# Two-layer transformer block on one core: score matmuls narrowed from 128 to 64 rows of the array, with two score streams in opposite halves

## The chip, the cores and the metric

The kernel runs on one core of one Trainium2 chip. The metric is the device time of one execution in microseconds (us); lower is better. Below, PE is TensorE, DVE is VectorE, ACT is ScalarE and POOL is GpSimd.

## The reference

Two pre-norm layers over x of shape (2, 512, 256). Layer 0 is rotary attention (16 heads of 16) and a mixture of 16 experts with one shared expert; layer 1 is causal attention and a gated FFN of width 704. Only the attentions are touched by the change:

```python
# layer 0; layer 1 has no rotary part, and masks scores above the diagonal
q = heads(x @ Wq.T + bq); k = heads(x @ Wk.T + bk); v = heads(x @ Wv.T + bv)
q = q * cos + rotate_half(q) * sin
k = k * cos + rotate_half(k) * sin
attn = softmax(einsum('bhqd,bhkd->bhqk', q, k) * D ** -0.5)
out = einsum('bhqk,bhkd->bhqd', attn, v)
x = x + out.reshape(B, S, E) @ Wo.T + bo
```

## The kernel before, in words

Everything is in one function, `two_layers`, with a hand-written instruction order for each engine and semaphores between them. Each layer's attention works through 8 groups; a group is one batch row and 4 heads over 512 positions. `attention(layer)` calls `attention_step` for c = -2 to 7, and a step overlaps three groups: group c+2 is projected and stacked (`has_a`), group c+1 gets its row maxima (`has_b`), and group c gets its transposed scores, exponentials and weighted values (`has_c`). Seven steps of each layer (c = 0 to 6) have both score streams; six of them (c = 0 to 5) have all three parts. One step runs over u = 0 to 15, in this order on PE:

- `scores(u)` (L370): one matmul of 512 keys (in layer 1, 128 to 512, by the causal limit) into bank 0 or 1. DVE takes its row maximum (`reduce`, L700; in layer 1 a masking operation, L708). Two banks, so `scores(u)` waits for the maximum of u-2 (`s1_reduced`).
- `scores_t(u)` (L382): the transposed scores, q streaming against k, into bank 2 or 3. ACT takes the exponential (L1044). `scores_t(u)` waits for the exponential of u-2 (`exp_done`).
- between them, at fixed u: `project` (L283 to L285, six matmuls of 192 columns each, at u = 0, 1, 3, 4), `turn` (L355, four transposes of a stack; at u = 1, 2, 5, 11 and two of them at 14), `turn_output` (L459, at u = 5), and `values` (L396, at u = 2 and three more places, `VALUES_AT`), which multiplies 128 positions by a 32-column block for each of four heads, each into its own 32 PSUM partitions, in two passes each.

How the operands lie: `QS` and `KS` hold, for every head, a slot of 64 columns with the high and low parts of q or k and, in q's, the row maximum that `split_max` puts in. A `turn` of two heads' slots gives 128 partitions: head 2p in rows 0 to 63, head 2p+1 in rows 64 to 127. `QT` keeps both heads of a pair together, so `QT[:, h // 2]` has 128 rows. `KT` has one 128-row plane for each of the four heads; only its own 64 rows are written (`take_kT` on ACT, two copies of 64 rows for each pair, L1016), and the other 64 stay zero from two memsets of POOL at the start (L1175). So the matmul runs over 128 rows, and the zeros cancel the neighbouring head:

```python
mm = pe.matmul(PS[:, bank, 0:keys], QT[s1][:, h // 2, qt * P:(qt + 1) * P],
               KT[s1][:, h, 0:keys], start=True, stop=True)
```

`kT_taken` counts the four copies of a group. The step is closed by DVE's `take_qT` (L693, the copy of q's turn at u = 14), on which the next step's first `scores` waits.

Of the kernel before, what the change touches and what calls it, by code (L numbers as in the profile page):

```python
# [67 lines left out]
def two_layers(nc, x, wqkv, bqkv, wo, bo, rope, mask, ident_in, router_w, router_b, ties, stream_w,  # L68
               stream_scale, down_scale, out):
    with ExitStack() as ctx:  # L70
        def sb(name, shape, dt=F32):
            return ctx.enter_context(nc.sbuf_tensor(name, shape, dt))
# [26 lines left out]
        QT = [sb(f"qT{s}", [P, 2, SEQ], F32R) for s in range(2)]  # L99
        KT = [sb(f"kT{s}", [P, HPG, SEQ], F32R) for s in range(2)]  # L100
        VS = [sb(f"v_stack{s}", [P, TPB, HPG, 32]) for s in range(2)]
# [98 lines left out]
        def in_layer(c, d):  # L200
            return 0 <= c + d < GROUPS


# [76 lines left out]
        def _(pe):  # L280
# [42 lines left out]
            def attention_step(layer, m, c):  # L323
# [36 lines left out]
                def scores(u):  # L360
                    g, h, qt = m + 1, u // TPB, u % TPB
                    keys = P * (qt + 1) if layer else SEQ
                    if u in (0, 8):
                        pe.wait_ge(qT_taken, 2 * g + u // 8 + 1)
                    if u % TPB == 0:
                        pe.wait_ge(kT_taken, 4 * g + h + 1)

                    need(pe, s1_reduced, 16 * g + u - 1)
                    bank = BANK_S1[u % 2]
                    mm = pe.matmul(PS[:, bank, 0:keys], QT[s1][:, h // 2, qt * P:(qt + 1) * P],  # L370
                                   KT[s1][:, h, 0:keys], start=True, stop=True)
                    mm.then_inc(s1_ready, 1)

                def scores_t(u):
                    kt, h = u // HPG, u % HPG
                    q0 = P * kt if layer else 0
                    if u in (0, 2):
                        pe.wait_ge(mT_taken, 2 * m + 1 + u // 2)

                    need(pe, exp_done, 16 * m + u - 1)  # L380
                    bank = BANK_S2[u % 2]
                    mm = pe.matmul(PS[:, bank, q0:SEQ], KT[s0][:, h, kt * P:(kt + 1) * P],  # L382
                                   QT[s0][:, h // 2, q0:SEQ], start=True, stop=True)
                    mm.then_inc(s2_ready, 1)
# [16 lines left out]
                for u in range(4 * TPB):  # L401
# [16 lines left out]
                    if has_b and u == 2:  # L418
                        need(pe, ident_r_ready, 1)
                        pe.wait_ge(kT_taken, 4 * m + 6)  # L420
                        turn(QS[s1], 1, BANK_T[1], qT_ready)
# [13 lines left out]
                    if has_a and u == F67[layer]:  # L435
                        pe.wait_ge(stack_lo, 3 * m + 9)
                        if has_b:
                            pe.wait_ge(kT_taken, 4 * m + 8)
                        turn(QS[s0], 0, BANK_T[0], qT_ready)
                        need(pe, ctx_done, m)  # L440
                        turn(KS[s0], 0, BANK_T[1], kT_ready)
# [142 lines left out]
        def _(dve):  # L584
# [57 lines left out]
            def attention_step(layer, m, c):  # L642
# [52 lines left out]
                def reduce(u):  # L695
                    g, h, qt = m + 1, u // TPB, u % TPB
                    keys = P * (qt + 1) if layer else SEQ
# [286 lines left out]
        def _(act):  # L984
# [16 lines left out]
            def attention_step(layer, m, c):  # L1001
                s0, s1 = c % 2, (c + 1) % 2
                has_c, has_b, has_a, has_o = (in_layer(c, d) for d in (0, 1, 2, -1))

                def take_kT(g, s, h):

                    p = h // 2
                    act.wait_ge(kT_ready, 2 * g + p + 1)
                    if h == 0:

                        need(act, s2_ready, 16 * g - 18)
                        need(act, zeroed, 1)
                    if h == 2:
                        need(act, s2_ready, 16 * g - 16)
                    rows = slice(64 * (h % 2), 64 * (h % 2) + 64)
                    act.copy(KT[s][rows, h, :], PS[rows, BANK_T[1 - p], :]).then_inc(kT_taken, 1)  # L1016

# [29 lines left out]
                for u in range(4 * TPB):  # L1047
                    if has_c:
                        exponentials(u)
                    if has_c and u == 1:  # L1050
                        take_mT(m, s0, 1)
                    if has_o and u == 3:
                        take_output(m - 1)
                    if has_b and u in (5, 6):
                        take_kT(m + 1, s1, u - 3)
                    if has_a and u in SPLIT_AT[layer]:
                        split_hi(SPLIT_AT[layer].index(u))
                    if has_b and u == 12:
                        take_mT(m + 1, s1, 0)
                    if layer == 0 and u == 10 and c in (GROUPS - 2, GROUPS - 1):  # L1060

                        split_expert(0, c - GROUPS + 2)
                    if has_a and u - F67[layer] in (0, 1):
                        take_kT(m + 2, s0, u - F67[layer])
                if c == -2:
# [104 lines left out]
        def _(pool):  # L1170
            own = Steps(pool_self)
            for s in range(2):
                own.done(pool.memset(QS[s][:, :, :].bitcast(F32), 0.0))
                own.done(pool.memset(KS[s][:, :, :].bitcast(F32), 0.0))
                own.done(pool.memset(KT[s][:, :, :].bitcast(F32), 0.0))  # L1175
                own.done(pool.memset(VS[s][:, :, :, :], 0.0))
# [192 lines left out]
```

## Time and profile before

| what | us |
|---|---|
| median of the three runs shown | 584.07 |
| those runs, lowest to highest | 581.49 to 584.25 |
| span of the profiled execution, first to last instruction | 584.0 |
| PE busy, weight loads (PEld) busy | 529.1, 400.8 |
| DVE, ACT, POOL busy | 377.6, 302.2, 207.3 |
| `scores` matmuls L370, 256 of them | 107.2 |
| `scores_t` matmuls L382, 256 of them | 96.0 |

The profiled execution has no time of its own beside its span; its 584.0 stands 0.07 under the median. A PE row's time is how long one matmul takes from start to end, and neighbours overlap, so what a matmul occupies is read from the distance of two starts. PEld is the weight load that goes ahead of a matmul. The shape behind a PE row (128\*128, 128\*32) is rows by columns of the array, and the next is rows by streamed columns.

### The profile page before, as it was taken

Reading aid. Unit: us, or ns where it says so; the run is one execution under the profiler, and the core shown is the slowest. Engines: PE = TensorE matmul, PEld = TensorE weight load, DVE = VectorE, ACT = ScalarE, POOL = GpSimd, SP = SyncE. Lnnn points to the kernel's source line nnn. Section 1 sums busy time; section 2 is a strip of 40 time slices with the busy share of each in tenths; the row PEclk is TensorE's granted clock in tenths of the full one; section 3 lists DMA queues with packets and bytes.
Section 4 is the critical chain, followed back from the end, with each engine's and each line's share of the span. In section 5 each row is a group of like instructions: output and inputs, shape, how many; then the busy total and the mean of one; then the engine's idle time right before and its main releaser. Section 6 shows DMA issues by size and latency. Waiting matters only on the chain.

```text
span 584.0 us, 9966 instructions
## 1 busy us (share of the span) xinstructions
PE 529.1 (91%) x3332; PEld 400.8 (69%) x3332; DVE 377.6 (65%) x956; ACT 302.2 (52%) x561; POOL 207.3 (35%) x241
## 2 busy tenths in 40 slices
PE   6789999999998786799999999789999997778995
PEld 6766665666544565688888888677777764467885
DVE  5687777777763679755555547777777778482214
ACT  4228777877876152233433334347777776425331
POOL 5044322443412013536544657012333333304443
PEclk9979999999999798899999999989999999889999
DMA  7200000000010000111011111000000000001002
GB/s 245 106 17 0 2 1 1 1 1 29 1 36 29 27 1 27 28 56 54 27 54 54 47 35 54 1 1 1 3 1 2 1 2 1 1 1 27 28 1 72
DMA packets 7240, 15.70 MB, mean 27 GB/s; under 512 B 1312, under 2 KB 2976, under 8 KB 7200
## 3 DMA queue, kind: packets, MB, share of 16 engines
q1 hardware_dynamic: 7200, 15.18, 8.2%
q8 instruction: 23, 0.38, 0.3%
q14 instruction: 17, 0.14, 0.1%
HBM read 14.13 MB, written 1.05 MB: 26 GB/s over the span
## 4 chain that ended last, share of the span: by engine, by line
PE 73%; DVE 15%; ACT 5%; issue 4%; DVEq 0%; POOL 0%
PE psum L283 13%; PE psum L285 12%; PE psum L284 12%; PE psum L370 11%; PE psum L396 9%; PE psum L382 8%; PE psum L355 5%; DVE maxes L700 2%; PE psum L459 1%; ACT probsT L1044 1%; PE psum L291 1%; DVE normed L609 1%; DVE xT_lo L618 1%; DVE masked_scores L708 1%; ACT xT_hi L994 1%
## 5 line engine op out<-in xcount | busy, mean ns | idle before, releaser
L1044 ACT ACTIVATE probsT<-psum 128x512 f32<-128x512 f32 (+3 forms) x256 | 127.5, 520 | 60.9 <-PE psum L382 59.5
L370 PE MATMUL psum<-kT,qT 128*128 128x512 f32 (+3 forms) x256 | 107.2, 423 | 5.9 <-DVE maxes L700 1.9
L1257 POOL TENSOR_TENSOR h_lo<-probsT,h_hi 128x512 fp32r<-128x512 f32 x46 | 59.7, 1297 | 137.6 <-ACT h_hi L1109 137.6
L700 DVE TENSOR_REDUCE maxes<-psum 128x1 f32<-128x512 f32 x128 | 85.6, 686 | 31.9 <-PE psum L370 30.5
L382 PE MATMUL psum<-qT,kT 128*128 128x512 f32 (+3 forms) x256 | 96.0, 385 | 3.1 <-ACT probsT L1044 2.5
L370 PEld LDWEIGHTS psum<-kT,qT 128*128 128x128 f32 x256 | 49.1, 192 | 45.6 <-DVE maxes L700 26.8
L283 PE MATMUL psum<-xT_hi,we_hi 128*128 128x512 f32 x184 | 75.2, 409 | 3.6 <-ACT xT_hi L994 3.2
L708 DVE CUSTOM_DVE_ANT_0 masked_scores<-psum,causal_mask 128x128 f32<-128x128 f32 (+3 forms) x128 | 60.5, 487 | 24.3 <-PE psum L370 23.2
L284 PE MATMUL psum<-xT_lo,we_hi 128*128 128x512 f32 x184 | 74.2, 404 | 0.0
L285 PE MATMUL psum<-xT_hi,we_lo 128*128 128x512 f32 x184 | 73.9, 402 | 0.0
L382 PEld LDWEIGHTS psum<-qT,kT 128*128 128x128 f32 x256 | 48.6, 191 | 24.7 <-ACT probsT L1044 10.8
L283 PE MATMUL psum<-we_hi,h_hi 128*128 128x256 f32 x184 | 53.3, 290 | 9.6 <-DVE resid L901 5.2
L886 DVE TENSOR_TENSOR probsT<-psum,probsT 128x512 f32<-128x512 f32 x34 | 23.5, 690 | 56.1 <-ACT probsT L1101 56.0
L396 PE MATMUL psum<-probsT,v_stack 128*32 128x512 f32 (+3 forms) x512 | 58.2, 527 | 1.5 <-ACT probsT L1044 0.9
L1109 ACT CAST h_hi<-probsT 128x512 fp32r<-128x512 f32 x46 | 28.6, 621 | 56.9 <-DVE probsT L886 37.1
L904 DVE SCALAR_TENSOR_TENSOR resid<-psum,route_c,resid 128x256 f32<-128x256 f32 x128 | 52.8, 474 | 0.0
L284 PE MATMUL psum<-we_lo,h_hi 128*128 128x256 f32 x184 | 52.7, 286 | 0.0
L285 PE MATMUL psum<-we_hi,h_lo 128*128 128x256 f32 x184 | 52.7, 286 | 0.0
L1192 POOL TENSOR_TENSOR we_lo<-stage_w,we_hi 128x768 fp32r<-128x768 f32 x23 | 43.4, 1889 | 24.4 <-ACT we_hi L1090 24.4
L1016 ACT CAST kT<-psum 64x512 fp32r<-64x512 f32 x64 | 37.0, 578 | 25.4 <-PE psum L355 24.4
L1101 ACT ACTIVATE probsT<-psum 128x512 f32<-128x512 f32 x34 | 20.3, 597 | 48.7 <-PE psum L285 48.7
L283 PEld LDWEIGHTS psum<-we_hi,h_hi 128*128 128x128 f32 x184 | 35.4, 192 | 13.1 <-DVE resid L901 4.3
(144 smaller groups left out, 999.7 us busy)
## 6 DMA issues: line engine op xcount, KB each, us to landing
stage_w<-in_stream_w SPq DMA_DIRECT2D x23, 384.0 KB, 3.1
stage_qkv<-in_wqkv SPq DMA_DIRECT2D x2, 768.0 KB, 6.9
resid<-in_x SPq DMA_DIRECT2D x2, 512.0 KB, 5.2
out<-resid SPq DMA_DIRECT2D x8, 128.0 KB, 2.0
b_qkv<-in_bqkv SPq DMA_DIRECT2D x2, 384.0 KB, 5.5
stage_wo<-in_wo SPq DMA_DIRECT2D x2, 256.0 KB, 5.6
b_o<-in_bo SPq DMA_DIRECT2D x2, 128.0 KB, 5.7
rope_tables<-in_rope SPq DMA_DIRECT2D x1, 256.0 KB, 8.7
```

The costliest lines, as they stand in the source:

```text
L283: pe.matmul(dst, left[0], right[0], start=start, stop=False, skip_group_check=skip)
L284: pe.matmul(dst, left[0], right[1], start=False, stop=False, skip_group_check=skip)
L285: return pe.matmul(dst, left[1], right[0], start=False, stop=stop, skip_group_check=skip)
L370: mm = pe.matmul(PS[:, bank, 0:keys], QT[s1][:, h // 2, qt * P:(qt + 1) * P], KT[s1][:, h, 0:keys], start=True, stop=True)
L382: mm = pe.matmul(PS[:, bank, q0:SEQ], KT[s0][:, h, kt * P:(kt + 1) * P], QT[s0][:, h // 2, q0:SEQ], start=True, stop=True)
L396: mm = pe.matmul(PS[32 * h:32 * h + 32, BANK_O, q0:SEQ], VS[s0][:, kt, h, :], PT[:, (4 * kt + h) % NRING, q0:SEQ], start=(kt == 0), stop=( ...
L700: dve.tensor_reduce(MX[s1][:, h, qt:qt + 1], PS[:, BANK_S1[u % 2], 0:keys], AX.X, ALU.max).then_inc(s1_reduced, 1)
L708: dve.tensor_tensor_reduce(out=masked[:, u % 2, 0:keys], in0=PS[:, BANK_S1[u % 2], 0:keys], in1=MASK[:, SEQ - keys:SEQ], scale=1.0, scalar ...
L904: ins = dve.scalar_tensor_tensor(X[:, tile, :], y, w, X[:, tile, :], ALU.mult, ALU.add)
L1044: act.activation(PT[:, u % NRING, q0:SEQ], PS[:, BANK_S2[u % 2], q0:SEQ], ACT.Exp, scale=SCALE).then_inc(exp_done, 1)
L1192: pool.tensor_tensor(WE[c % 4][1][:, :], stage_w[c % 2][:, :], WE[c % 4][0][:, :].bitcast(F32), ALU.subtract).then_inc(we_lo, 1)
L1257: pool.tensor_tensor(H[1][:, :], HF[half], H[0][:, :].bitcast(F32), ALU.subtract).then_inc(h_lo, 1)
```

## The change

`scores` and `scores_t` read only the 64 rows of their own head. `KT` shrinks from four planes to two, is filled by one 128-row copy for each pair instead of two of 64 rows, and needs no zeros. `scores` walks the heads in another order, 1, 0, 1, 0, ... and then 3, 2, 3, 2, ... (`max_head`), while `scores_t` keeps 0, 1, 2, 3, so that `scores(u)` and `scores_t(u)` use opposite halves; query tiles then go 0, 0, 1, 1, 2, 2, 3, 3. The number of matmuls and their order by kind stay.

```diff
--- before.py
+++ after.py
@@ -97,7 +97,7 @@
         QS = [sb(f"q_stack{s}", [P, TPB * HPG, SLOT], F32R) for s in range(2)]
         KS = [sb(f"k_stack{s}", [P, TPB * HPG, SLOT], F32R) for s in range(2)]
         QT = [sb(f"qT{s}", [P, 2, SEQ], F32R) for s in range(2)]
-        KT = [sb(f"kT{s}", [P, HPG, SEQ], F32R) for s in range(2)]
+        KT = [sb(f"kT{s}", [P, 2, SEQ], F32R) for s in range(2)]
         VS = [sb(f"v_stack{s}", [P, TPB, HPG, 32]) for s in range(2)]
         NRING = 8
         PT = sb("probsT", [P, NRING, SEQ])
@@ -199,6 +199,14 @@
         def in_layer(c, d):
             return 0 <= c + d < GROUPS
+
+        def max_head(u):
+
+
+            return 2 * (u // 8) + 1 - u % 2, u % 8 // 2
+
+        def head_rows(h):
+            return slice(SLOT * (h % 2), SLOT * (h % 2 + 1))
@@ -358,29 +366,30 @@
                     mm.then_inc(ready, 1)
                 def scores(u):
-                    g, h, qt = m + 1, u // TPB, u % TPB
+                    g, (h, qt) = m + 1, max_head(u)
                     keys = P * (qt + 1) if layer else SEQ
+                    rows = head_rows(h)
                     if u in (0, 8):
                         pe.wait_ge(qT_taken, 2 * g + u // 8 + 1)
-                    if u % TPB == 0:
-                        pe.wait_ge(kT_taken, 4 * g + h + 1)
+                        pe.wait_ge(kT_taken, 2 * g + u // 8 + 1)
                     need(pe, s1_reduced, 16 * g + u - 1)
                     bank = BANK_S1[u % 2]
-                    mm = pe.matmul(PS[:, bank, 0:keys], QT[s1][:, h // 2, qt * P:(qt + 1) * P],
-                                   KT[s1][:, h, 0:keys], start=True, stop=True)
+                    mm = pe.matmul(PS[:, bank, 0:keys], QT[s1][rows, h // 2, qt * P:(qt + 1) * P],
+                                   KT[s1][rows, h // 2, 0:keys], start=True, stop=True)
                     mm.then_inc(s1_ready, 1)
                 def scores_t(u):
                     kt, h = u // HPG, u % HPG
                     q0 = P * kt if layer else 0
+                    rows = head_rows(h)
                     if u in (0, 2):
                         pe.wait_ge(mT_taken, 2 * m + 1 + u // 2)
                     need(pe, exp_done, 16 * m + u - 1)
                     bank = BANK_S2[u % 2]
-                    mm = pe.matmul(PS[:, bank, q0:SEQ], KT[s0][:, h, kt * P:(kt + 1) * P],
-                                   QT[s0][:, h // 2, q0:SEQ], start=True, stop=True)
+                    mm = pe.matmul(PS[:, bank, q0:SEQ], KT[s0][rows, h // 2, kt * P:(kt + 1) * P],
+                                   QT[s0][rows, h // 2, q0:SEQ], start=True, stop=True)
                     mm.then_inc(s2_ready, 1)
                 def values(m, s0, kt):
@@ -417,7 +426,7 @@
                         scores_t(u)
                     if has_b and u == 2:
                         need(pe, ident_r_ready, 1)
-                        pe.wait_ge(kT_taken, 4 * m + 6)
+                        pe.wait_ge(kT_taken, 2 * m + 3)
                         turn(QS[s1], 1, BANK_T[1], qT_ready)
                     if has_a and u in (3, 4):
                         project(1, u - 3)
@@ -435,7 +444,7 @@
                     if has_a and u == F67[layer]:
                         pe.wait_ge(stack_lo, 3 * m + 9)
                         if has_b:
-                            pe.wait_ge(kT_taken, 4 * m + 8)
+                            pe.wait_ge(kT_taken, 2 * m + 4)
                         turn(QS[s0], 0, BANK_T[0], qT_ready)
                         need(pe, ctx_done, m)
                         turn(KS[s0], 0, BANK_T[1], kT_ready)
@@ -693,7 +702,7 @@
                     dve.tensor_copy(QT[s][:, p, :], PS[:, BANK_T[p], :]).then_inc(qT_taken, 1)
                 def reduce(u):
-                    g, h, qt = m + 1, u // TPB, u % TPB
+                    g, (h, qt) = m + 1, max_head(u)
                     keys = P * (qt + 1) if layer else SEQ
                     dve.wait_ge(s1_ready, 16 * g + u + 1)
                     if layer == 0:
@@ -1002,18 +1011,10 @@
                 s0, s1 = c % 2, (c + 1) % 2
                 has_c, has_b, has_a, has_o = (in_layer(c, d) for d in (0, 1, 2, -1))
-                def take_kT(g, s, h):
-
-                    p = h // 2
+                def take_kT(g, s, p):
                     act.wait_ge(kT_ready, 2 * g + p + 1)
-                    if h == 0:
-
-                        need(act, s2_ready, 16 * g - 18)
-                        need(act, zeroed, 1)
-                    if h == 2:
-                        need(act, s2_ready, 16 * g - 16)
-                    rows = slice(64 * (h % 2), 64 * (h % 2) + 64)
-                    act.copy(KT[s][rows, h, :], PS[rows, BANK_T[1 - p], :]).then_inc(kT_taken, 1)
+                    need(act, s2_ready, 16 * g - 18 + 2 * p)
+                    act.copy(KT[s][:, p, :], PS[:, BANK_T[1 - p], :]).then_inc(kT_taken, 1)
                 def take_mT(g, s, p):
                     act.wait_ge(mT_ready, 2 * g + p + 1)
@@ -1051,8 +1052,8 @@
                         take_mT(m, s0, 1)
                     if has_o and u == 3:
                         take_output(m - 1)
-                    if has_b and u in (5, 6):
-                        take_kT(m + 1, s1, u - 3)
+                    if has_b and u == 5:
+                        take_kT(m + 1, s1, 1)
                     if has_a and u in SPLIT_AT[layer]:
                         split_hi(SPLIT_AT[layer].index(u))
                     if has_b and u == 12:
@@ -1060,8 +1061,8 @@
                     if layer == 0 and u == 10 and c in (GROUPS - 2, GROUPS - 1):
                         split_expert(0, c - GROUPS + 2)
-                    if has_a and u - F67[layer] in (0, 1):
-                        take_kT(m + 2, s0, u - F67[layer])
+                    if has_a and u == F67[layer]:
+                        take_kT(m + 2, s0, 0)
                 if c == -2:
                     norm_hi(2 * layer, 1)
@@ -1172,7 +1173,6 @@
             for s in range(2):
                 own.done(pool.memset(QS[s][:, :, :].bitcast(F32), 0.0))
                 own.done(pool.memset(KS[s][:, :, :].bitcast(F32), 0.0))
-                own.done(pool.memset(KT[s][:, :, :].bitcast(F32), 0.0))
                 own.done(pool.memset(VS[s][:, :, :, :], 0.0))
             pool.wait_ge(pool_self, own.n)
             for s in range(2):
```

On ACT, one step of layer 0 (kT is what `take_kT` writes, probsT the exponentials). Before:

```order
68 L1020 CAST qT1<-psum 128x512 [waits mT_ready]
69 L1044 ACTIVATE probsT<-psum 128x512 [waits s2_ready] x2
70 L1016 CAST kT0<-psum 64x512 [waits zeroed,s2_ready,kT_ready]
71 L1044 ACTIVATE probsT<-psum 128x512 [waits s2_ready]
72 L1016 CAST kT0<-psum 64x512 [waits kT_ready]
73 L1044 ACTIVATE probsT<-psum 128x512 [waits s2_ready] x2
```

and now:

```order
56 L1021 CAST qT1<-psum 128x512 [waits mT_ready]
57 L1045 ACTIVATE probsT<-psum 128x512 [waits s2_ready] x2
58 L1017 CAST kT0<-psum 128x512 [waits s2_ready,kT_ready]
59 L1045 ACTIVATE probsT<-psum 128x512 [waits s2_ready] x3
```

One cast of 128 rows stands where two of 64 rows stood on both sides of an exponential. On PE, u = 6 to 11 of a step of layer 0 (psum<-kT is `scores`, psum<-qT `scores_t`). Before:

```order
204 L370 MATMUL psum<-kT0,qT0 128x512 [waits s1_reduced]
205 L382 MATMUL psum<-qT1,kT1 128x512 [waits exp_done]
206 L396 MATMUL psum<-probsT,v_stack1 32x512 [waits v_stacked,o_taken,exp_done]
207 L396 MATMUL psum<-probsT,v_stack1 32x512 x3
208 L370 MATMUL psum<-kT0,qT0 128x512 [waits s1_reduced]
209 L382 MATMUL psum<-qT1,kT1 128x512 [waits exp_done]
210 L370 MATMUL psum<-kT0,qT0 128x512 [waits s1_reduced,kT_taken,qT_taken]
211 L382 MATMUL psum<-qT1,kT1 128x512 [waits exp_done]
```

and now:

```order
203 L378 MATMUL psum<-kT0,qT0 128x512 [waits s1_reduced]
204 L391 MATMUL psum<-qT1,kT1 128x512 [waits exp_done]
205 L405 MATMUL psum<-probsT,v_stack1 32x512 [waits v_stacked,o_taken,exp_done]
206 L405 MATMUL psum<-probsT,v_stack1 32x512 x3
207 L378 MATMUL psum<-kT0,qT0 128x512 [waits s1_reduced]
208 L391 MATMUL psum<-qT1,kT1 128x512 [waits exp_done]
209 L378 MATMUL psum<-kT0,qT0 128x512 [waits s1_reduced,kT_taken,qT_taken]
210 L391 MATMUL psum<-qT1,kT1 128x512 [waits exp_done]
```

Nothing moved here; what changed is the rows of the array that each L378 and L391 uses, which these rows don't show.

## Rows read from the trace of the kernel before

**Rows 1.** The page: span, busy times of PE, granted clock in 40 slices.
```profile
span 584.0 us, 9966 instructions
...
PE 529.1 (91%) x3332; PEld 400.8 (69%) x3332; DVE 377.6 (65%) x956; ACT 302.2 (52%) x561; POOL 207.3 (35%) x241
...
PEclk9979999999999798899999999989999999889999
```

**Rows 2.** Windows: one full step of layer 0, then one of layer 1; engines' busy time.
```profile
98.00:116.10 18.10, 18.01 (x117) 11.24 (x117) 13.71 (x27) 13.64 (x26) 6.45 (x12) 1.00 0.01 1
435.75:450.67 14.92, 14.73 (x120) 10.65 (x116) 11.28 (x43) 10.93 (x26) 4.39 (x8) 1.00 0.01 2
```

**Rows 3.** The chain that ended last, over the same step of layer 0, by line.
```profile
by line: PE psum L370 30.0%; PE psum L396 22.0%; PE psum L382 19.3%; PE psum L355 10.0%; PE psum L285 4.9%; PE psum L284 4.9%; PE psum L283 4.5%; DVE maxes L700 3.9%; PE psum L459 2.5%; issue 0.4%
```

**Rows 4.** Waits in that step: who waited for whom, us, times, longest.
```profile
ACT probsT L1044 <- PE psum L382: 4.3, 8, 1.7
...
PEld psum L370 <- DVE maxes L700: 3.3, 5, 0.8
...
PEld psum L370 <- DVE qT L693: 0.4, 1, 0.4
```

**Rows 5.** Timeline of PE in that step: start us, duration us, instruction.
```profile
103.55 0.39 PE L382 MATMUL psum<-qT,kT 128*128 128x512 f32 x1
103.78 0.25 PE L283 MATMUL psum<-wqkv_hi,xT_hi 128*128 128x192 f32 x1
...
104.69 0.40 PE L382 MATMUL psum<-qT,kT 128*128 128x512 f32 x1
104.92 0.46 PE L355 MATMUL psum<-ident_r,k_stack 128*128 128x128 f32 x4
...
105.60 0.48 PE L370 MATMUL psum<-kT,qT 128*128 128x512 f32 x1
105.91 0.40 PE L382 MATMUL psum<-qT,kT 128*128 128x512 f32 x1
106.24 1.06 PE L396 MATMUL psum<-probsT,v_stack 128*32 128x512 f32 x8
107.24 0.50 PE L370 MATMUL psum<-kT,qT 128*128 128x512 f32 x1
107.57 0.39 PE L382 MATMUL psum<-qT,kT 128*128 128x512 f32 x1
107.80 0.39 PE L370 MATMUL psum<-kT,qT 128*128 128x512 f32 x1
...
108.52 0.50 PE L370 MATMUL psum<-kT,qT 128*128 128x512 f32 x1
```

**Rows 6.** Timeline there: the last four value matmuls; a weight load (PEld) behind them.
```profile
106.69 0.61 PE L396 MATMUL psum<-probsT,v_stack 128*32 128x512 f32 x4
...
107.34 0.19 PEld L382 LDWEIGHTS psum<-qT,kT 128*128 128x128 f32 x1
```

**Rows 7.** Timeline of DVE behind the matmul of 107.24.
```profile
107.77 1.29 DVE L700 TENSOR_REDUCE maxes<-psum 128x1 f32<-128x512 f32 x2 [0.97 <-PE psum L370]
```

**Rows 8.** Timeline of PE in a step of layer 1: two score matmuls of 256 columns.
```profile
444.91 0.28 PE L370 MATMUL psum<-kT,qT 128*128 128x256 f32 x1
445.03 0.29 PE L382 MATMUL psum<-qT,kT 128*128 128x256 f32 x1
```

**Rows 9.** Timeline of PE between the layers: first matmuls behind eight of 16 rows (L527).
```profile
208.05 0.50 PE L283 MATMUL psum<-xT_hi,we_hi 128*128 128x512 f32 x1
208.39 0.40 PE L284 MATMUL psum<-xT_lo,we_hi 128*128 128x512 f32 x1
```

**Rows 10.** The page's groups: the half-height copies; count, busy us, mean ns, idle before.
```profile
L1016 ACT CAST kT<-psum 64x512 fp32r<-64x512 f32 x64 | 37.0, 578 | 25.4 <-PE psum L355 24.4
```

**Rows 11.** Timeline of the start: POOL's last memset, and DVE's first wait behind the memsets.
```profile
9.28 0.11 POOL L1182 MEMSET rdenom<- 128x16 f32 x1
...
16.41 0.56 DVE L664 TENSOR_TENSOR qkv<-psum,b_qkv 128x384 f32<-128x384 f32 x1 [1.75 <-issue]
```

## The prediction

> **What bounds the kernel now.** The page comes first: PE is busy 91% of the span, and the granted clock stands at 9 in tenths (full speed) in all but a few slices [rows 1]. Busy is not the same as bound, so I look at one attention step in a window. A step of layer 0 lasts 18.10 us, of which PE is busy 18.01, DVE 13.71 and ACT 13.64; a step of layer 1 lasts 14.92, with 14.73, 11.28 and 10.93 [rows 2]. The chain over that step of layer 0 is PE's to 95.7%; the one other engine on it is DVE, with its maximum L700 at 3.9% [rows 3]. The waits agree: ACT waited 4.3 us and the weight loads of `scores` only 3.3 us for the maxima [rows 4]. So a step is an in-order string of matmuls, and what counts is the distance of their starts. I read that in PE's timeline:
> - Two 512-column score matmuls with nothing between them start 0.23 us apart (107.57 to 107.80), and so do a score and a projection (103.55 to 103.78) or a score and a transpose (104.69 to 104.92) [rows 5]. The weights are loaded under the matmul that runs: the load for L382 starts at 107.34, behind the start of L370 at 107.24 [rows 5, 6].
> - The value matmuls use 32 of the array's columns. Eight of them take 1.00 us (106.24 to 107.24), in two waves of four that start 0.45 us apart [rows 5, 6]. Four in different parts of the array run at once. That is the trace's one showing of such an overlap, and it is by columns.
> - Changing between the full array and those parts costs time on both sides. From the last score to the first value matmul it is 0.33 us (105.91 to 106.24) instead of 0.23: 0.10 to empty the array. Behind it the first score takes 0.33 to the next start (107.24 to 107.57): 0.10 because its weights were not loaded ahead [rows 5].
> - Behind a block of transposes the first score takes 0.31 (105.60 to 105.91), 0.08 over 0.23; going into one costs nothing [rows 5].
>
> **The change part by part.** The sum is made against the profiled span, 584.0, which stands 0.07 under the median of the runs; a difference over 0.5%, some 2.9 us, can be told from no change.
>
> *Switches added.* A score matmul now uses 64 rows by 128 columns; projections and transposes stay at 128 by 128. In a full step, scores border on four projection blocks, which makes 8 changes of shape where there was none, and on five blocks of transposes (u = 1, 2, 5, 11, 14). Leaving these already costs 0.08, so I count only going in: 5. That makes 13 new ones. What a change to 64 rows costs, no row shows. Below is nothing, as going into a transpose shows; above is 0.20, the value block's 0.10 and 0.10. The nearest row by kind is the one that changes rows: behind eight matmuls of 16 rows the next full one takes 0.34 us to its neighbour (208.05 to 208.39) [rows 9], so the load is not ahead there either. I take 0.10 to empty and 0.08 for the load, 0.18 in all: 13 x 0.18 = 2.34 us a step. The value blocks pay today and go on paying. The Trainium skill's page "TensorEngine Tiling (Array Packing)", section Tiling Modes, speaks against this change: it says that going to another tiling mode, though not to another tile of the same mode, drains TensorE. By that all 13 are charged; by the transposes' free entry none is, and the time would be the 566 of the first rival.
>
> *Overlap won.* `scores` and `scores_t` of one u now sit in opposite halves with different banks. The bounds are no gain and the whole 0.23 of the second; I take full overlap, since the four value matmuls do it [rows 6]. Right behind a switch, though, the second one's weights come after the first one's. The floor for two such loads is the distance of two short scores, 0.12 us [rows 8], so such a pair wins 0.23 - 0.12 = 0.11. In layer 0: pairs 3, 4, 5, 6 and 14 stand alone between blocks, 5 x 0.11 = 0.55. Pair 15 runs on into pair 0 of the next step, but that ends at DVE's copy of q, for which the load waited 0.4 [rows 4]: 0.11. Pairs 10 and 11 win 0.11 + 0.23 = 0.34. Pairs 7 to 9 and 12, 13 go at DVE's pace: the maximum of 7 starts at 107.77, two take 1.29 us [rows 7], and score 9 starts at 108.52 when the first is out [rows 5]. Only the last pair of each wins, 2 x 0.11 = 0.22. The singles at u = 1 and 2 have no partner. Sum 1.22. In layer 1 a stream has 128 to 512 columns, and for 256 and under the start distance is 0.12 already [rows 8], the loads' floor. Only pairs with 384 or more on both sides win; five (u = 4 to 7, and 3 in part) at some 0.1: 0.5 us.
>
> *The sum.* Six full steps a layer: layer 0 6 x (2.34 - 1.22) = +6.7, layer 1 6 x (2.34 - 0.5) = +11.0. Step c = 6 has no projections and only four turns: 4 x 0.18 = 0.72 against the wins, -0.5 and +0.2. Step c = -1 has one score stream, with projections at its head and DVE's pace behind: about +1.0 a layer, from 8 switches of which the later ones are waited out. Together 6.7 + 11.0 - 0.5 + 0.2 + 2.0 = +19.4.
>
> *What takes some of it back.* The switch ahead of score 12 falls where PE waits for the maxima anyway (the 3.3 us of [rows 4] lie in this half): 0.18 x 14 steps = 2.5. ACT copies a pair with one cast of 128 rows instead of two of 64 that took 578 ns each [rows 10]. The new one lies between as long as one of those (ACT is free 1.2 us more in a step) and as long as two (nothing won); it streams the same columns, so I take the first. But PE, not ACT, is late, so I give it 0.1 us in 14 steps, 1.4. Were that cover gone, the first score of a step would wait for one cast, as it does for head 0's now.
>
> *At nothing.* KT's two memsets: POOL's last memset starts at 9.28, and the first on DVE that needs it starts at 16.41, behind the projections [rows 11]; if POOL were late by 7 us it would show. The order of heads: `split_max` still waits for the same eight maxima, and in layer 1 the key counts have the same sum in each half of a step; the small ones just come first, where PE has most else to do. Fewer semaphore counts for `kT_taken`: scores 4 and 12 lose a wait that was long met.
>
> Result: 584.0 + 19.4 - 3.9 = 599.5, so 600 is the forecast: slower.
>
> **The rivals.**
> - *A change of rows costs nothing; faster.* The loads go ahead into the other half or behind the running matmul, as they do for full ones [rows 6]. Then the 31.5 us of switches vanish (2.34 x 12 + 0.72 x 2 + 2.0), lone pairs win 0.23 for 0.11 (5 x 0.12 x 7 = 4.2), and the 2.5 taken back goes too: 599.5 - 31.5 - 4.2 + 2.5 = 566. For it: entering a transpose costs nothing. Against it: values and L527 on both sides. It decides where one switch costs under about 0.10.
> - *Half price:* only the emptying or only the load is paid, 0.10. That takes off 0.08 x 13 x 12 = 12.5 and about 1.5 in the edge steps: 599.5 - 14.0 = 585.5, no change.
> - *The change doesn't do what it says:* the halves don't overlap, because matmuls issue in order and the shape only costs. The wins fall away, 7 x 1.22 + 7 x 0.5 = 12.0: 612.
> - *The clock:* the chip grants half speed (1.2 GHz) to an array that works at half height. PE is the bound, so this costs tens of us, over 620. For it only that the clock fell in slices where PE was thin [rows 1]; the value blocks, a quarter of the array's width each, keep 1.00 in this step [rows 2].
>
> **How the numbers follow.** Forecast (switches 0.18, overlap) 0.38; free 0.33; half price 0.15; no overlap 0.10; clock 0.04. Half price gives 0.11 to no change and 0.02 to either side. The forecast's lowest end gives 0.02 to no change and its other 0.36 to slower. Slower 0.36 + 0.10 + 0.04 + 0.02 = 0.52, same 0.02 + 0.11 = 0.13, faster 0.33 + 0.02 = 0.35. The range must hold the free case and the case without overlap: 563 to 614. The likeliest case alone, with 0.14 to 0.20 a switch (0.04 x 13 x 12 = 6 less, 3 more), is 593 to 603.
>
> **What would show it.** Score rows should read 64\*128. Overlap is right if L391 starts within about 0.12 us of L378 in pairs 3 to 6, where it was 0.23 to 0.31. The price is right if a score next to a projection shows 0.33 instead of 0.23, and the first matmul of the block takes longer to its neighbour. A full step should come out at 18.9 us in layer 0 and 16.5 in layer 1. I am wrong if both steps shrink, if weight loads of projections still start under the score ahead, or if the granted clock falls inside the steps.

## The result, and the profile after

| | before | after |
|---|---|---|
| median us | 582.78 | 634.20 |
| lowest to highest (4 runs each) | 580.45 to 584.25 | 630.01 to 638.76 |
| profiled span | 584.0 | 628.3 |
| mean granted clock, profiled run | 0.971 | 0.907 |

The ratio is 1.0843, with a 95% interval of 1.0789 to 1.0898: slower by 8.4%, beyond the top of the range. Here and below, medians are of all runs of a kernel, and ratios leave out runs more than 1.5% above its fastest. The mean granted clock was 0.890 to 0.907 in the four runs of the changed kernel. Two things happened, and the profile tells them apart. The page of the changed kernel first:

```profile
span 628.3 us, 9898 instructions
...
PE 567.2 (90%) x3332; PEld 395.3 (63%) x3332; DVE 377.0 (60%) x956; ACT 285.4 (45%) x529; POOL 203.5 (32%) x239
...
PEclk9965999999996897999999999555699999698999
```

PE is as busy by share as before; the clock row is what differs from [rows 1]: a run of 5s where layer 1's attention begins, and a 6 and 5 at layer 0's. The steps come next. These windows of the changed kernel are one full step of layer 0, one of layer 1, and a stretch at the start of layer 0's attention (columns as in [rows 2]):

```profile
116.05:135.14 19.09, 18.43 (x119) 9.84 (x118) 13.76 (x27) 12.47 (x24) 6.43 (x12) 1.00 0.00 1
465.17:481.55 16.38, 15.79 (x119) 9.64 (x118) 11.00 (x43) 9.98 (x24) 4.39 (x8) 1.00 0.01 2
43.80:64.20 20.40, 20.04 (x75) 10.79 (x74) 9.33 (x19) 8.85 (x16) 6.05 (x11) 0.50 0.00 0
```

At full clock a step grew from 18.10 to 19.09 and from 14.92 to 16.38 [rows 2]; 18.9 and 16.5 were expected. The third row is the other thing: 20 us in which the array is granted half speed, with PE busy to 98%. PE's timeline of the changed kernel shows what a step is now made of (L378 is `scores`, L391 `scores_t`, L291 to L293 a projection, L363 and L468 transposes, L405 `values`):

```profile
113.76 0.27 PE L293 MATMUL psum<-wqkv_hi,xT_lo 128*128 128x192 f32 x1
113.96 0.50 PE L378 MATMUL psum<-kT,qT 64*128 64x512 f32 x1
113.97 0.50 PE L391 MATMUL psum<-qT,kT 64*128 64x512 f32 x1
114.39 0.35 PE L291 MATMUL psum<-wqkv_hi,xT_hi 128*128 128x192 f32 x1
114.59 0.28 PE L292 MATMUL psum<-wqkv_lo,xT_hi 128*128 128x192 f32 x1
...
115.25 0.50 PE L378 MATMUL psum<-kT,qT 64*128 64x512 f32 x1
115.25 0.50 PE L391 MATMUL psum<-qT,kT 64*128 64x512 f32 x1
115.68 0.54 PE L363 MATMUL psum<-ident_r,k_stack 128*128 128x128 f32 x4
116.05 0.62 PE L468 MATMUL psum<-ident,outT 128*128 128x128 f32 x4
116.60 0.49 PE L378 MATMUL psum<-kT,qT 64*128 64x512 f32 x1
```

The shape reads 64\*128, and the two matmuls of a pair start together (115.25 both). A lone pair, one between blocks of another shape, occupies 0.43 us (115.25 to 115.68). Each change of shape costs: the last matmul of a projection is followed after 0.20 us (113.76 to 113.96), where the neighbours inside a projection are 0.11 apart; and the first takes 0.20 to its neighbour (114.39 to 114.59), for 0.09 in the kernel before. The block of transposes to the next score takes 0.55 (116.05 to 116.60).

Where the 44.3 us of span went, by the first and last `turn_output` of each layer: to the first one of layer 0 8.9 us, its steps 7.0, from there to the first one of layer 1 19.4, its steps 9.3, the rest -0.2. The steps at full clock hold only a part of it. By `turn_output` a step of layer 0 grew by 0.96 and one of layer 1 by 1.46; six of each, with -0.3 and +0.1 for the steps c = 6, would be 14.3 us, an estimate that comes near the forecast's net 15.5. The other some 30 us belong to the low clock: it stood at half speed for 118.6 us after and for 36.4 before.

```profile
36.00:40.00 4.00, 2.87 (x8) 1.49 (x8) 2.97 (x7) 1.72 (x3) 2.48 (x5) 0.66 0.00 0
44.00:48.00 4.00, 4.00 (x14) 2.84 (x15) 1.27 (x4) 2.20 (x4) 0.00 (x0) 0.50 0.00 0
60.00:64.00 4.00, 3.64 (x16) 0.99 (x14) 2.07 (x6) 2.52 (x6) 1.43 (x3) 0.50 0.00 0
64.00:68.00 4.00, 4.00 (x30) 1.96 (x28) 3.27 (x6) 3.25 (x6) 0.07 (x1) 0.93 0.00 0
```

These windows of the changed kernel show the clock (third number from the end) fall at about 37 us, while step c = -1 goes at DVE's pace, and come back 27 us later, near the end of step c = 0. The kernel before falls near the same place, at 41 us, and has it back in 3.4 us:

```profile
40.00:44.00 4.00, 3.88 (x18) 2.57 (x16) 3.57 (x7) 1.17 (x3) 1.81 (x4) 0.62 0.02 4
44.00:48.00 4.00, 3.59 (x25) 3.04 (x24) 3.33 (x7) 3.42 (x5) 0.42 (x1) 0.95 0.00 0
```

It had also lost the clock at the head of c = -1 (27 to 34 us) and regained it there after 6.8 us, under full-height work; the changed kernel did not fall there. In layer 1 the changed kernel's clock fell at 395.6 us, in step c = -1 with PE busy throughout, and stayed down for 54.6 us; before it fell at 389.4 for 3.4 us. In the windows of the changed kernel DVE's and ACT's work drops with the clock, since everything waits for PE.

### The profile page after: what moved, and what is told of

The parts are those of the page before. It is cut to its first block, busy times and chain, and to the rows that moved or that the text cites. A ratio compares the mean times of both kernels' runs of the same rounds, so it can differ in the third digit from the quotient of the medians.

```text
span 628.3 us, 9898 instructions
## 1 busy us (share of the span) xinstructions
PE 567.2 (90%) x3332; PEld 395.3 (63%) x3332; DVE 377.0 (60%) x956; ACT 285.4 (45%) x529; POOL 203.5 (32%) x239
## 4 chain that ended last, share of the span: by engine, by line
PE 75%; DVE 15%; issue 4%; ACT 3%; DVEq 0%; POOL 0%
PE psum L291 14%; PE psum L378 13%; PE psum L293 12%; PE psum L292 12%; PE psum L405 9%; PE psum L363 7%; PE psum L391 5%; DVE maxes L709 3%; PE psum L299 1%; PE psum L468 1%; DVE normed L618 1%; DVE xT_lo L627 1%; DVE q_stack L731 1%; ACT xT_hi L1003 1%; ACT probsT L1045 1%
## 5 line engine op out<-in xcount | busy, mean ns | idle before, releaser
L378 PE MATMUL psum<-kT,qT 64*128 64x512 f32 (+3 forms) x256 | 116.0, 491 | 13.8 <-DVE maxes L709 6.5
L391 PE MATMUL psum<-qT,kT 64*128 64x512 f32 (+3 forms) x256 | 112.8, 485 | 3.0 <-ACT probsT L1045 2.8
L378 PEld LDWEIGHTS psum<-kT,qT 64*128 64x128 f32 x256 | 49.3, 206 | 71.1 <-DVE maxes L709 30.8
L291 PE MATMUL psum<-xT_hi,we_hi 128*128 128x512 f32 x184 | 74.5, 405 | 3.6 <-ACT xT_hi L1003 3.2
L293 PE MATMUL psum<-xT_hi,we_lo 128*128 128x512 f32 x184 | 73.6, 400 | 0.0
L405 PE MATMUL psum<-probsT,v_stack 128*32 128x512 f32 (+3 forms) x512 | 64.9, 583 | 1.8 <-ACT probsT L1045 1.2
L391 PEld LDWEIGHTS psum<-qT,kT 64*128 64x128 f32 x256 | 47.4, 203 | 25.6 <-issue 12.0
L291 PE MATMUL psum<-we_hi,h_hi 128*128 128x256 f32 x184 | 53.2, 289 | 8.6 <-DVE resid L910 5.2
L895 DVE TENSOR_TENSOR probsT<-psum,probsT 128x512 f32<-128x512 f32 x34 | 23.5, 690 | 54.7 <-ACT probsT L1102 54.6
L293 PE MATMUL psum<-we_hi,h_lo 128*128 128x256 f32 x184 | 52.3, 284 | 0.0
L291 PE MATMUL psum<-wqkv_hi,xT_hi 128*128 128x192 f32 x128 | 44.1, 345 | 6.6 <-DVE xT_lo L627 5.0
L1216 POOL TENSOR_SCALAR_AFFINE_SELECT probsT<-probsT 128x512 f32<-128x512 f32 x32 | 20.3, 635 | 82.7 <-ACT probsT L1045 82.7
L363 PEld LDWEIGHTS psum<-ident_r,q_stack 128*128 128x128 f32 x256 | 27.6, 149 | 27.6 <-issue 19.6
```

The costliest lines, as they stand in the source:

```text
L291: pe.matmul(dst, left[0], right[0], start=start, stop=False, skip_group_check=skip)
L293: return pe.matmul(dst, left[1], right[0], start=False, stop=stop, skip_group_check=skip)
L363: mm = pe.transpose(PS[:, bank, t * P:(t + 1) * P].bitcast(F32R), stack[:, t * HPG + 2 * p:t * HPG + 2 * p + 2, :].rearrange("p h w -> p ( ...
L378: mm = pe.matmul(PS[:, bank, 0:keys], QT[s1][rows, h // 2, qt * P:(qt + 1) * P], KT[s1][rows, h // 2, 0:keys], start=True, stop=True)
L391: mm = pe.matmul(PS[:, bank, q0:SEQ], KT[s0][rows, h // 2, kt * P:(kt + 1) * P], QT[s0][rows, h // 2, q0:SEQ], start=True, stop=True)
L405: mm = pe.matmul(PS[32 * h:32 * h + 32, BANK_O, q0:SEQ], VS[s0][:, kt, h, :], PT[:, (4 * kt + h) % NRING, q0:SEQ], start=(kt == 0), stop=( ...
```

## The experiments

Three theories for the clock. **A:** half-height work does not bring back a full clock that fell. **B:** the pauses at the changes of shape keep it down, at any height. **C:** something at the start, such as the order of heads. `...` in the edits stands for code that is left as it was.

**bench.** The pieces by themselves, from x's data, each phase behind some 9 us of idle PE.

```python
runs = [(p_full, 60), (p_half_same, 60), (p_pair, 60), (p_full_six, 20), (p_pair_six, 20),
        (p_lone_six, 20), (p_full, 60)]
# p_pair: one 64-row matmul of 512 columns in each half; six: six full-height ones of 192 columns
```

> Leaves out the whole computation: it streams matmuls over parts of x in phases of some 10 to 30 us, each behind some 9 us of idle PE, and returns x. Phases, each from a cold start: 60 full-height matmuls of 512 columns; 60 of 64 rows, all in one half; 60 pairs in opposite halves; 20 times (two full-height of 512, six full-height of 192); 20 times (a pair in opposite halves, six of 192); 20 times (one of 64 rows, six of 192); 60 full-height again; at last 40 full-height, then pair and six, pairs, one half, without a pause. Theory A (half-height work does not bring the full clock back once it fell): full-height phases get 1.00 again a few us in, the phase in one half stays at 0.50 to its end, pair and six later than full and six. Theory B (the pauses at the changes of shape keep it low): the phase in one half and the one of pairs get 1.00 back like the full one, since they change no shape; only those with six stay at 0.50. Both: in the last phase at full clock, a pair alone between sixes occupies 0.43 us, and the first of the six 0.20 to its neighbour instead of 0.09.

In the order of the phases: one half (60 matmuls); pairs, at first and then; full and six, at first and then; pair and six; lone and six. The columns are PE, PEld, ACT, POOL, clock, DMA share, GB/s.

```profile
34.30:60.30 26.00, 25.96 (x60) 19.41 (x60) 0.00 (x0) 0.00 (x0) 0.50 0.00 1
69.20:74.80 5.60, 5.60 (x26) 4.47 (x28) 0.00 (x0) 0.00 (x0) 0.50 0.00 0
74.80:86.80 12.00, 11.09 (x96) 10.07 (x92) 0.00 (x0) 0.85 (x1) 0.98 0.01 1
94.80:98.60 3.80, 3.80 (x14) 3.42 (x15) 0.00 (x0) 0.00 (x0) 0.50 0.00 0
98.60:119.60 21.00, 20.97 (x148) 19.31 (x147) 0.00 (x0) 0.00 (x0) 0.99 0.00 1
128.40:173.50 45.10, 45.00 (x160) 32.77 (x160) 0.00 (x0) 0.00 (x0) 0.50 0.00 0
182.30:227.30 45.00, 44.96 (x140) 32.76 (x140) 0.00 (x0) 0.00 (x0) 0.50 0.00 0
```

One half alone never gets the clock, in 26 us without a pause: A. Pairs in both halves get it, and full and six does; but pair and six, which joins the two kinds of work and adds only changes of shape, stays at 0.50 for 45 us: B. Neither alone is the whole. Lone and six, which has both, stays at 0.50 as well. In the last phase, at full clock, the pairs start 0.23 us apart (28 distances from 286.33 to 292.70), as full-height matmuls do: a pair costs what one matmul does. Pair and six took 1.3 us and kept 1.00.

**bench2.** The same frame; pauses without a change of shape, and each shape for long from full clock.

```python
def drain(ins):
    count[0] += 1
    ins.then_inc(drained, 1)
    pe.wait_ge(drained, count[0])
```

> Leaves out the whole computation, as bench did. Three phases from a cold start: 20 times (two full-height of 512, wait for their end, six full-height of 192, wait for their end), so pauses at the same two places as a pair between sixes but no change of shape; 20 times (three pairs in opposite halves, six of 192); 20 times (two of 64 rows in one half, six of 192). Then four phases that first run 40 full-height matmuls, so at full clock, and then one shape for long: 40 times (pair, six); 100 of 64 rows in one half; 40 times (one of 64 rows, six); 40 times (two full-height, wait, six, wait). If pauses alone keep the clock down, the first phase stays at 0.50 for all its length, as pair and six did for 45 us; if only half-height work does, it gets 1.00 within some 6 us like full and six. Three pairs to a six: back at 1.00 within some 10 us, since the array is fuller. Two in one half and six: stays at 0.50. From full clock: pair and six keeps 1.00 for its 50 us (the changed kernel's steps do); 100 in one half: open, and if it falls, narrow work loses the clock by itself.

The trace has no record of the clock before the fourth phase, so its column says nothing there and the durations have to tell. Groups of PE in the phase of full and six with waits, then of three pairs and six, then, at full clock, of pair and six:

```profile
L59 PE MATMUL psum<-stream,weights 128*128 128x192 f32 x120 | 31.9, 434 | 1.2
```

```profile
L59 PE MATMUL psum<-stream,weights 128*128 128x192 f32 x120 | 32.0, 435 | 0.0
```

```profile
L59 PE MATMUL psum<-stream,weights 128*128 128x192 f32 x222 | 34.1, 288 | 0.0
```

A 192-column matmul takes 434 ns at half clock (the same in bench's pair and six at 0.50) and 288 at full. So full-height work with pauses stayed at half clock over all its 58 us: pauses alone suffice, B without A. These pauses are longer than a change of shape's: at half clock they add some 0.40 us each to the distance of the starts (a round takes 2.93 us where the columns alone take 2.14), and a change of shape adds some 0.27 in bench (2.25 for 1.71). Three pairs to a six did not get it back in 62 us either, against the expectation; two in one half and six did not in 54, as expected. From full clock every one of the four kept it, the drained one (66 us), pair and six (47) and one half (23) among them. What keeps a full clock is not enough to regain it. That fits the changed kernel, which runs at 1.00 through most steps and yet has 27 and 55 us at half speed in the layers' openings.

**same_half.** `max_head` returns `2 * (u // 8) + u % 2`, so both matmuls of a u share a half.

```diff
-            return 2 * (u // 8) + 1 - u % 2, u % 8 // 2
+            return 2 * (u // 8) + u % 2, u % 8 // 2
```

> The changed kernel with heads 0, 1, 0, 1 and 2, 3, 2, 3 in scores, so that both matmuls of one u use the same half. If the overlap is what a pair wins, a lone pair takes 0.21 us longer and a full step of layer 0 lasts about 19.1 + 7 x 0.21 = 20.6 us (in runs, the second of one pair may still overlap the first of the next); the time some 15 to 25 us over the changed kernel's, 650. If the halves never overlapped, the step stays at 19.1 and the time at 634.

Median 653.16, ratio 1.115 (1.1086 to 1.1214) to the kernel before; 650 was expected. The trace is of its longest execution, 690.15 us at a mean clock of 0.832, so only a step at full clock is compared, one of layer 0:

```profile
140.27:160.97 20.70, 20.02 (x118) 10.52 (x118) 14.00 (x27) 12.54 (x24) 6.42 (x12) 1.00 0.00 1
```

It lasts 20.70 us for 19.09: the overlap is real and worth 1.6 us a step. In a pair the second now starts 0.34 behind the first (123.05 and 123.39 in PE's timeline) and the pair occupies 0.66 (to 123.71), for 0.43. The expectation of 20.6 held.

**order_full and swap_full.** The kernel before at full height, with the heads taken in another order. `order_full` has `max_head`'s; the first score of a step then needs head 1, the second of two copies. `swap_full` starts with head 0 and turns `scores_t`'s order instead:

```diff
+        def unit_head(u):
+            return 2 * (u // 8) + u % 2, u % 8 // 2
...
-                    g, h, qt = m + 1, u // TPB, u % TPB
+                    g, (h, qt) = m + 1, unit_head(u)
...
-                    kt, h = u // HPG, u % HPG
+                    kt, h = u // HPG, u % HPG ^ 1
```

> The kernel before with the new order of heads alone, all matmuls at full height; the first scores of a step waits for two copies of 64 rows instead of one. If the order is free: 584 to 590, of which up to 0.6 us a step for the later copy. Theory C (the order costs): over 600, with the clock down as in the changed kernel.

> The kernel before, all at full height, with a control order: scores takes heads 0, 1, 0, 1 and then 2, 3, 2, 3, scores_t heads 1, 0, 3, 2 (its exponentials stay where they were, values picks them by head). So the two streams are in opposite halves while scores(0) waits for the first of the two copies only. If order_full's 14 us were the wait for the second copy: 584 to 588 here, steps of 18.1 to 18.3 and 14.9 to 15.2 us. If the order itself costs: some 598 again.

`order_full` took 598.71 (ratio 1.0261, 1.0196 to 1.0326), with steps of 19.3 in layer 0; `swap_full` 584.86 (0.9995, 0.9961 to 1.0028), with steps of 18.17 and 15.11. Both kept a clock like the kernel before (0.967 and 0.973 in the profiled runs), so the order doesn't pull it down. What costs 1.2 us a step in `order_full` is one wait, ahead of the step's first score; the first row is from its waits, the second from PE's timeline:

```profile
PEld psum L377 <- issue: 2.1, 2, 1.5
...
123.29 0.47 PE L377 MATMUL psum<-kT,qT 128*128 128x512 f32 x1 [1.10 <-issue]
```

That score starts 1.73 us behind the one ahead of it, for 0.57 in `swap_full`. The rows name no releaser; that it is the second copy follows from the edit, since this score needs head 1 in the one and head 0 in the other. The changed kernel has one cast of 128 rows (587 ns, as long as one of 64 rows in [rows 10]), and no wait of that length in its step. C falls, as far as the order goes.

**late_narrow and swap_late.** Narrow matmuls from c = 1 on only, in those two orders.

```diff
+        def rows_of(layer, c, u, h):
+            return slice(SLOT * (h % 2), SLOT * (h % 2 + 1)) if c >= 1 else slice(0, P)
```

> The kernel before with its zeroed four-plane kT and its copies, with the new order of heads, and with 64-row matmuls only from step c = 1 of each layer on; steps c = -1 and 0 stay at full height. Theory A and B (the clock stays down because the narrow matmuls meet a clock that has just fallen): the clock comes back in step c = 0 as before, full steps last 19.1 us in layer 0 and 16.4 in layer 1 as in the changed kernel, so 584 + 5 x 0.96 + 5 x 1.46 + some 3 for the layers' ends = 599, mean clock 0.96 or more. Theory C (the clock is pulled down by the new order of heads or anything else at the start): over 620.

> swap_full with 64-row matmuls from c = 1 on, so a narrow steady state without the waits that late_narrow had. If the changed kernel's clock was low because narrow work met a clock that had just fallen: the clock is back before c = 1 and stays at 1.00 to the end of c = 6, steps 19.1 and 16.4 us, 584 + 5 x 0.96 + 5 x 1.46 + 3 = 599. If narrow steps lose the clock by themselves: low stretches inside c = 1 to 6, over 615.

`late_narrow` took 668.45 (1.1422, 1.1363 to 1.1481), the worst of all and not 599: its narrow steps, which also wait for the second copy, lose the clock again and again, 0.74 over 50 to 200 us. `swap_late` took 628.96 (1.074, 1.0672 to 1.0808), not 599 either. Its layer 0 went as expected and its layer 1 did not; the windows are c = 1 to 7 of layer 0 and the middle of layer 1's steps:

```profile
57.00:178.00 121.00, 114.61 (x715) 59.16 (x714) 86.53 (x164) 88.00 (x162) 39.61 (x65) 1.00 0.03 9
420.00:468.00 48.00, 47.04 (x216) 28.68 (x208) 19.54 (x73) 19.73 (x44) 8.15 (x15) 0.51 0.00 1
```

Layer 0 kept 1.00 with steps of 19.2. Layer 1, whose score streams are shorter, lost the clock inside its narrow steps and got it back 48 us later. So the openings are not the only place; that part of the expectation fell. The changed kernel held 1.00 through such steps of layer 1:

```profile
450.50:538.50 88.00, 80.87 (x602) 47.63 (x594) 61.55 (x232) 53.39 (x126) 26.69 (x44) 1.00 0.01 1
```

The openings themselves are the clearest result of this run. With c = -1 and 0 at full height, the first `turn_output` of layer 0 comes at 70.13 us, for 77.84 in the changed kernel and 68.97 before; and from layer 0's last to layer 1's first it is 225.79 us, for 247.14 and 227.76. These are the windows, `swap_late`'s and then the changed kernel's:

```profile
189.86:415.65 225.79, 204.64 (x1233) 172.85 (x1231) 148.89 (x388) 90.96 (x152) 87.92 (x67) 0.98 0.10 30
```

```profile
200.55:447.69 247.14, 226.27 (x1232) 183.74 (x1231) 150.02 (x388) 88.73 (x147) 87.89 (x67) 0.87 0.09 28
```

So 7.7 and 21.4 us, 29 in all, go with the narrow openings, their switches included. The run also has the kernel before's four planes, its two copies and its memsets, which no run separates from the height in layer 1; in layer 0 `filled` does.

**filled.** The changed kernel plus one full-height matmul behind each score of c = -1, u = 5 to 15.

```diff
                     if has_b:
                         scores(u)
+                    if has_b and not has_c and u >= 5:
+                        if u == 5:
+                            pe.wait_ge(wsplit_hi, 2 * layer + 2)
+                        pe.matmul(PS[:, 2, 0:SEQ], WO[0][:, 0, 0:P], ...)
```

> The changed kernel with one more full-height 512-column matmul (WO against itself, into bank 2, read by nobody) behind each scores of u = 5 to 15 in step c = -1 of both layers. It is extra work only. If the low clock at the start of each layer is what costs beyond the switches: the clock is at 1.00 from c = 0 on, and of the 27 and 55 us at 0.50 most goes: some 610. If the fill does nothing to the clock, 634 or more.

In layer 0 it did what the theory says: no fall at the opening.

```profile
38.00:64.00 26.00, 25.40 (x139) 14.13 (x139) 20.02 (x38) 16.09 (x28) 8.17 (x16) 1.00 0.00 1
...
385.00:422.00 37.00, 37.00 (x117) 22.29 (x117) 15.59 (x55) 10.01 (x17) 3.11 (x6) 0.50 0.00 1
```

Its first `turn_output` came at 71.53 instead of 77.84, with more work ahead of it: at least 6.3 us of the 8.9 are the clock's. In layer 1 the clock had fallen at 384.6 us, before the fill began at 390.7, and stayed down for 37.5 us; another low stretch of as much came at the end. The trace is of the fastest of four runs, 624.83; the others took 640.87 to 650.21, above the changed kernel's 630 to 639. With a median of 644.60, no gain is shown, and the expected 610 fell.

**swap_some and some_l0.** swap_full with 64 rows only for u = 6 to 14 of steps c = 0 to 6, where they border on no projection; then the same in layer 0 alone.

```diff
+            return ... if not layer and 6 <= u < 15 and 0 <= c < GROUPS - 1 else slice(0, P)
```

> swap_full with 64-row matmuls only for u = 6 to 14 of the steps with both streams, where they border on value and transpose blocks and on no projection. From the transpose block of u = 5 to that of u = 14 the changed kernel took 8.42 us in layer 0 against 9.06 before, and 6.49 against 6.73 in layer 1: 7 x 0.64 + 7 x 0.24 = 6.2 less, 578 us, if the clock holds. If the thinner stream costs the clock, low stretches inside the steps and over 590.

> swap_some with the 64-row matmuls in layer 0 only (u = 6 to 14, steps c = 0 to 6): its steps of layer 0 lasted 17.66 us against 18.17, those of layer 1 won nothing (15.13 against 15.11) and lost the clock once. Seven times 0.5 us less than swap_full: 581 to 582, ratio 0.994, if the clock holds as it did in layer 0; 584 or more if it falls there in other runs.

`swap_some` took 583.87 (0.996, 0.9918 to 1.0002), not 578: layer 0's steps took 17.67 us for 18.17, but layer 1's won nothing (15.13) and lost the clock once more. `some_l0` took 581.74 in 12 runs (0.9956, 0.9917 to 0.9995), as expected; under 1% from the kernel before, it counts as no change, though its steps of layer 0 are shorter by 0.5 us:

```profile
84.63:102.29 17.66, 16.85 (x119) 10.00 (x118) 13.73 (x27) 13.71 (x26) 6.45 (x12) 1.00 0.00 1
```

It uses the overlap where the shape changes anyway, next to the value blocks. So the edit that costs 8.4% everywhere costs nothing there.

## Why the prediction was wrong

- **The direction** was right: slower, given 0.52. The time was not: 600 in 563 to 614, measured 634.2.
- **The step that failed** is the clock. The sum put nothing for it, the range was drawn without it, and as a rival it stood at 0.04 and over 620, its mechanism put as the chip granting half speed to an array at half height. The runs show two causes: bench's one half alone stayed at 0.50 for 26 us, and bench2's full-height work with pauses for 58. Neither takes a full clock away in bench2; both fail to bring a fallen one back. The working took the 1.00 of the value blocks as evidence against the rival; that shows only that a full clock is kept, while the question was whether a fallen one comes back. The fall at c = -1 stood in the profile before, in the slices under 9 of [rows 1]; it should have been asked what the changed c = -1 and c = 0 do there. Some 29 of the 44 us are this: swap_late, with full-height openings, has 29 less there, and the account by steps leaves some 30.
- **Price of a switch**, forecast 0.18: measured 0.20 at a projection, 0.09 to empty and 0.11 for the load. The Trainium skill's page "TensorEngine Tiling (Array Packing)", section Tiling Modes, says that a change of tiling mode drains TensorE; this trace agrees, with 0.09 us more ahead of each change between 128 and 64 rows at a projection. Leaving transposes was counted as paid already and was not: from `turn_output` to the next score it is 0.55 us for 0.38 in the kernel before, and over the five places some 0.8 us a step. In all some 2.4 us a step (8 x 0.20 + 0.8) for 2.34.
- **Overlap won**, forecast 0.11 for a lone pair: too small. Both loads go at once (they start at 115.24 and 115.25), so a pair takes 0.43 where same_half's takes 0.66: 0.23. A step of layer 0 wins 1.6 us by it (same_half), for 1.22. Part goes to DVE: its maxima hold 16.2% of the chain in the changed step, for 3.9% in [rows 3].
- **The steps** grew by 0.99 and 1.46 us, where 18.9 - 18.1 = 0.8 and 16.5 - 14.9 = 1.6 were forecast. The terms behind them were off and nearly cancel, so that sum came out partly by luck.
- **Steps c = 6**: -0.3 in layer 0 and +0.1 in layer 1 for -0.5 and +0.2.
- **At nothing**: the cast was right (587 ns). An order of heads in opposite halves costs nothing at full height (swap_full, 0.9995); the changed kernel's own was only tried together with the second copy's wait. The memsets' removal was not tried by itself.
- **The free switch** and **no overlap**, 0.33 and 0.10, are both out.
- **A reading**: the shares of [rows 3] overlap and add to 102.4%; PE's come to 98.1, not 95.7. Nothing hangs on it.
- **Still open**: what in layer 1 makes a narrow step lose a full clock in one run and keep it in another. filled's runs lie 25 us apart, and no run here tells why.

## What to carry to other kernels

A narrower matmul saves nothing by itself; it wins only where two run in different halves side by side, and each border with another shape costs 0.2 us here. Count the borders in the instruction order, and use the narrow shape in long runs or next to blocks that change shape anyway. Where PE is the bound and its clock falls somewhere in the profile, ask of each change whether the stream behind the fall is still as full, in rows and in time. Test it from a cold start, that is behind idle time at half clock: here work that kept a full clock did not regain a lost one.

## What the runs showed of the hardware

- Two 64-row matmuls in opposite halves run at the cost of one: in bench, pairs of 512 columns follow each other at 0.23 us, as single full-height ones do, and in the changed kernel the two of a pair start within 0.01 us.
- Full-height matmuls with a wait for their own end after every second and sixth stayed at half clock for 58 us (434 ns for 192 columns); without the waits the clock came back after 3.8.
- At full clock the same stream with waits kept it for 66 us, and one half for 23.
- 64-row matmuls in one half, without a pause, stayed at half clock for 26 us; pairs in both halves had the full clock back after 5.6.
- A copy of a turned stack takes 587 ns on ACT with 128 rows and 578 with 64.
